# Attention stage: GpSimd's long instructions in another place in each round, and another order of VectorE's work

### What does this kernel compute?

```python
def attn(x, ...):                       # x is the layernormed input, per batch 256 x 256
    q, k, v = proj(wq, bq), proj(wk, bk), proj(wv, bv)
    q_fft, k_fft, v_fft = rfft(q), rfft(k), rfft(v)
    attn_fft = abs(q_fft * freq_mod * conj(k_fft * freq_mod))
    attn = softmax(irfft(attn_fft))     # over time
    out = irfft(rfft(attn) * v_fft) @ wo.T + bo
    h = x + out
    return layernorm(h) * ln_gamma + ln_beta
...
    r = decay * r + kt * vt             # xattn: here kt = vt = the context's row
...
x = x + attn(_layernorm(x), ...)
x = x + xattn(_layernorm(x), ctx, ctx, ...)
x = x + ffn(_layernorm(x), ...)
```

### Which lines change?

On GpSimd, the squares of the context move from the end of a round to the start of the next one, the first layernorm's `rstd` comes right behind them, and the addition of `beta` and the copy `ln_x` follow only after VectorE has written `em_lo` and `en_pair`; the second layernorm's `rstd` ends the round, and the work on batch i-2 that stood in round i-1 now stands in round i. On VectorE, the statistics of the next batch (`stats1`, `spread1`) move ahead of `em_lo`, the statistics of the attended batch (`attended_spread`) move behind `gs` and `zrow`, and `pm_lo`/`pn_lo` now stand between the centring (`tt`) and the residual. No instruction is added or dropped in a round.

```diff
--- before.py
+++ after.py
@@ -317,34 +317,55 @@
                     pool.wait_ge(ln1_ve, i + 1)
                     nc.gpsimd.tensor_tensor(rstd1[:, :], ve1[:, :], mhalf[:, :], ALU.pow).then_inc(ln1_rstd, 1)
 
-                def body(i, front, back, ahead):
+                def added_beta(j):
+                    nc.gpsimd.tensor_tensor(resid[:, j], resid[:, j], beta[:, :].rearrange("p (o e) -> p o e", o=1).broadcast_to([P, SB, E]), ALU.add).then_inc(bx_ready, 1)
+
+                def deviation2(j):
+                    pool.wait_ge(ln2_aggr, (j + 1) * 2)
+                    pool.sem_inc(waited, 1)
+                    nc.gpsimd.tensor_scalar(ve2[:, :], mv2[:, :, 1], EPS, None, ALU.add).then_inc(ln2_ve, 1)
+                    pool.wait_ge(ln2_ve, j + 1)
+                    nc.gpsimd.tensor_tensor(rstd2[:, :], ve2[:, :], mhalf[:, :], ALU.pow).then_inc(ln2_rstd, 1)
+
+                def squares(j, first):
+                    if first:
+                        pool.wait_ge(ctx_loaded, 16 * (KB + len(later_cols)))
+                    else:
+                        pool.wait_ge(sums_ready, j * KB)
+                    nc.gpsimd.tensor_tensor(sq[:, :, :], ctx_all[:, :, j, :], ctx_all[:, :, j, :], ALU.mult).then_inc(sq_ready, 1)
+
+                def body(i, front, back, ahead, end):
+                    if end:
+                        squares(i - 2, isinstance(i, int) and i == 2)
+                    if ahead:
+                        deviation1(i + 1)
+                    if back:
+                        pool.wait_ge(e_lo_ready, i * 2)
+                    if end:
+                        added_beta(i - 2)
                     if front:
                         pool.wait_ge(xn_ready, (i + 1) * 2)
                         if not isinstance(i, int) or i > 0:
                             pool.wait_ge(h_ready, i)
                         nc.gpsimd.tensor_copy(ln_x[:, i % LN_RING], xn[:, :, :]).then_inc(xn_saved, 1)
-                    if ahead:
-                        deviation1(i + 1)
-                    if back:
-                        j = i - 1
-
-                        nc.gpsimd.tensor_tensor(resid[:, j], resid[:, j], beta[:, :].rearrange("p (o e) -> p o e", o=1).broadcast_to([P, SB, E]), ALU.add).then_inc(bx_ready, 1)
-                        pool.wait_ge(ln2_aggr, (j + 1) * 2)
-                        pool.sem_inc(waited, 1)
-                        nc.gpsimd.tensor_scalar(ve2[:, :], mv2[:, :, 1], EPS, None, ALU.add).then_inc(ln2_ve, 1)
-                        pool.wait_ge(ln2_ve, j + 1)
-                        nc.gpsimd.tensor_tensor(rstd2[:, :], ve2[:, :], mhalf[:, :], ALU.pow).then_inc(ln2_rstd, 1)
-                        pool.wait_ge(ctx_loaded, 16 * (KB + len(later_cols)))
-                        if not isinstance(j, int) or j > 0:
-                            pool.wait_ge(sums_ready, j * KB)
-                        nc.gpsimd.tensor_tensor(sq[:, :, :], ctx_all[:, :, j, :], ctx_all[:, :, j, :], ALU.mult).then_inc(sq_ready, 1)
+                    if end:
+                        deviation2(i - 2)
                 deviation1(0)
                 pool.wait_ge(w_hi, len(hi) + 1)
                 for name in lo:
                     every = tuple([slice(None)] * len(shape[name]))
                     nc.gpsimd.tensor_tensor(lo[name][every], raw[name], hi[name][every], ALU.subtract).then_inc(w_lo, 1)
                 pool.wait_ge(rows_loaded, 16 * NROWS)
-                program(body, pool)
+                body(0, True, False, True, False)
+                body(1, True, True, True, False)
+                body(2, True, True, True, True)
+                with pool.Fori(3, B - 1) as i:
+                    body(i, True, True, True, True)
+                body(B - 1, True, True, False, True)
+                body(B, False, True, False, True)
+                squares(B - 1, False)
+                added_beta(B - 1)
+                deviation2(B - 1)
 
             @block.scalar
             def _(act):
@@ -475,6 +496,8 @@
                     dve.wait_ge(y_done, j + 1)
                     dve.wait_ge(xn_saved, j + 1)
                     nc.vector.tensor_tensor(hh[:, :, :].rearrange("p k e -> p (k e)"), bank[7][:, :], ln_x[:, j % LN_RING].rearrange("p k e -> p (k e)"), ALU.add).then_inc(h_ready, 1)
+
+                def attended_spread(j):
                     dve.wait_ge(h_ready, j + LN_RING)
                     for k in range(SB):
                         nc.vector.bn_stats(st2[:, k, :], hh[:, k, :]).then_inc(ln2_stats, 1)
@@ -483,11 +506,12 @@
                     for k in range(SB):
                         nc.vector.bn_aggr(mv2[:, k, :], st2[:, k, :]).then_inc(ln2_aggr, 1)
 
-                def residual(j):
-
+                def centred(j):
                     dve.wait_ge(ln2_aggr, j * 2 + 2)
                     for k in range(SB):
                         nc.vector.scalar_tensor_tensor(tt[:, k, :], hh[:, k, :], mv2[:, k, 0:1], gamma[:, :], ALU.subtract, ALU.mult).then_inc(t_ready, 1)
+
+                def residual(j):
                     dve.wait_ge(t_ready, j * 2 + 2)
                     dve.wait_ge(ln2_rstd, j + 1)
                     dve.wait_ge(bx_ready, j + 1)
@@ -504,6 +528,9 @@
                     if front:
                         dve.wait_ge(fx_copied, i + 1)
                         nc.vector.tensor_tensor(fxt_lo[:, :, :].rearrange("p k f -> p (k f)"), bank[0][:, :], fxt_hi[:, :, :].rearrange("p k f -> p (k f)"), ALU.subtract).then_inc(fx_lo_ready, 1)
+                    if ahead:
+                        stats1(i + 1)
+                        spread1(i + 1, False)
                     if back:
                         dve.wait_ge(e_ready, j * 4 + 4)
                         nc.vector.tensor_tensor(em_lo[:, :], em[:, :], em_hi[:, :], ALU.subtract).then_inc(e_lo_ready, 1)
@@ -516,9 +543,8 @@
                         nc.vector.tensor_tensor(gs[:, :, :].rearrange("p k f -> p (k f)"), bank[5][:, :], vs[:, :, :].rearrange("p k f -> p (k f)"), ALU.mult).then_inc(g_ready, 1)
 
                         nc.vector.tensor_copy(zrow[:, :], bank[5][0:1, 0:E]).then_inc(zrow_ready, 1)
-                    if ahead:
-                        stats1(i + 1)
-                        spread1(i + 1, False)
+                    if end:
+                        attended_spread(i - 2)
                     if back:
                         dve.wait_ge(z_turned, j + 1)
                         nc.vector.reciprocal(rz[:, :], bank[4][:, 0:KB]).then_inc(rz_ready, 1)
@@ -533,12 +559,13 @@
                     if ahead:
                         layernorm1(i + 1, False)
                     if end:
-                        residual(i - 2)
+                        centred(i - 2)
                     if front:
                         dve.wait_ge(p_ready, i * 4 + 4)
                         nc.vector.tensor_tensor(pm_lo[:, :], pm[:, :], pm_hi[:, :], ALU.subtract).then_inc(p_lo_ready, 1)
                         nc.vector.tensor_tensor(pn_lo[0:1, :], pn[:, :], pn_hi[0:1, :], ALU.subtract).then_inc(p_lo_ready, 1)
                     if end:
+                        residual(i - 2)
                         decayed_sums(i - 2)
 
                 body(0, True, False, True, False)
@@ -548,6 +575,8 @@
                 body(B - 1, True, True, False, True)
                 body(B, False, True, False, True)
                 attended(B - 1)
+                attended_spread(B - 1)
+                centred(B - 1)
                 residual(B - 1)
                 decayed_sums(B - 1)
```

### What did one profiled run look like?

The page is one execution under the profiler, slowest core; times in us unless marked ns, Lnnn a source line. Parts: engine busy times, 40 slices in busy tenths (PEclk is TensorE's granted clock), DMA queues, the critical chain, the costliest instruction groups (busy, mean ns, idle before and its releaser), DMA issues. The chain is left out here.

```text
span 1040.5 us, 24997 instructions
## 1 busy us (share of the span) xinstructions
PE 899.4 (86%) x8969; PEld 781.6 (75%) x8969; DVE 675.0 (65%) x1955; ACT 383.7 (37%) x885; POOL 308.9 (30%) x368
## 2 busy tenths in 40 slices
PE   1869999999899999999999951995599999998884
PEld 0657777777677887888887751995599999998874
DVE  6548888888645677777776547564256555655884
ACT  1435556555222333333333220332144444442221
POOL 4114333444301001001010004777222222206773
PEclk8889999999989999999999765998699999998997
DMA  4398000000110100100100002222244444323553
GB/s 150 92 340 374 20 20 20 20 10 20 52 42 2 43 23 22 40 20 20 40 12 23 12 22 84 102 100 97 94 150 133 151 132 151 102 81 111 152 151 82
DMA packets 68494, 86.17 MB, mean 83 GB/s; under 512 B 8891, under 2 KB 60495, under 8 KB 67151
## 3 DMA queue, kind: packets, MB, share of 16 engines
q1 hardware_dynamic: 50788, 57.51, 17.0%
q0 software_dynamic: 6144, 16.79, 5.2%
q10 hardware_dynamic: 11498, 11.03, 3.2%
HBM read 43.22 MB, written 37.88 MB: 78 GB/s over the span
## 5 line engine op out<-in xcount | busy, mean ns | idle before, releaser
L1022 PEld LDWEIGHTS bank<-blend_hi,a_part 128*128 128x128 f16 x3072 | 106.7, 97 | 57.1 <-DVE blend_hi L840 46.8
L931 ACT ACTIVATE state<-bank 128x32 f32<-128x32 f32 x256 | 50.6, 198 | 209.5 <-PE bank L1022 207.1
L1022 PE MATMUL bank<-blend_hi,a_part 128*128 128x16 f16 x3072 | 116.8, 170 | 8.4 <-DVE blend_hi L840 8.2
L840 DVE TENSOR_TENSOR blend_hi<-gate,state 128x32 f16<-128x32 f32 x256 | 49.2, 192 | 86.4 <-ACT state L931 86.0
L1622 POOL DMA_INDIRECT picked_rows<-expert_out,slot_rank x64 | 64.2, 1002 | 64.2 <-POOLq L1440 45.0
L1324 POOL DMA_INDIRECT dispatched<-tok,slot_rank x64 | 65.6, 1024 | 29.0 <-issue 19.2
L760 POOL TENSOR_SCALAR ve_in<-mv_in 128x2 f32<-128x2 f32 x16 | 3.5, 219 | 233.3 <-DVE mv_in L799 233.3
L1581 DVE TENSOR_TENSOR slots_x_lo<-bank,slots_x_hi 128x512 fp32r<-128x512 f32 x40 | 27.7, 692 | 57.4 <-ACT slots_x_hi L1537 57.4
L1022 PE MATMUL bank<-blend_lo,a_part 128*128 128x16 f16 x1024 | 64.3, 171 | 0.0
L571 PE MATMUL bank<-fwd,xn 128*128 128x256 f32 x128 | 35.5, 425 | 23.9 <-DVE xn L432 23.9
L843 DVE TENSOR_TENSOR blend_lo<-blend,blend_hi 128x32 f16<-128x32 f32 x256 | 49.2, 192 | 8.9
(11 more groups left out here) (271 smaller groups left out, 2797.1 us busy)
## 6 DMA issues: line engine op xcount, KB each, us to landing
dispatched<-zeros SPq DMA_DIRECT2D x10, 1024.0 KB, 16.0
tok<-dispatched SPq DMA_DIRECT2D x40, 256.0 KB, 2.6
expert_out<-tok ACTq DMA_DIRECT2D x40, 256.0 KB, 2.2
resid<-in_x SPq DMA_DIRECT2D x16, 256.0 KB, 2.7
tok<-in_ctx_t SPq DMA_DIRECT2D x2, 2048.0 KB, 11.7
x_after_attention<-resid SPq DMA_DIRECT2D x16, 256.0 KB, 2.1
resid<-x_after_attention SPq DMA_DIRECT2D x16, 256.0 KB, 2.7
tok<-xf SPq DMA_DIRECT2D x16, 256.0 KB, 2.4
```

The source lines that it names most:

```text
L840: nc.vector.tensor_tensor(blend_hi[:, :, :], gate[q][:, :, t, :], before, ALU.mult).then_inc(hi_ready, 1)
L931: nc.scalar.activation(state[q][:, :, t, :], acc[q][:, :, t, :], ACT.Tanh, scale=1.0 / (A_UP * UP)).then_inc(tanh_done, 1)
L1022: last = nc.tensor.matmul(acc[q][:, m, t, :], a_part[i][:, k, m * P:(m + 1) * P], operand[:, k, :], start=False, stop=False, skip_group_ch ...
```

### What were the times without the change?

| | before |
|---|---|
| median of 3 runs | 1041.34 us (1038.62 to 1043.12) |
| the profiled execution: its time, its span | 1042.58 us, 1040.5 us |
| busy in the whole span: PE, DVE, ACT, POOL | 86%, 65%, 37%, 30% |
| one round, 130.43 to 144.71 us: length | 14.28 us |
| busy in that round: PE, DVE, ACT, POOL | 13.22, 12.09, 8.20, 5.44 us |
| granted TensorE clock in that round | 1.00 of full speed |
| busy at 60 to 130.43 us (70.43 us): PE, DVE, POOL | 58.65, 50.84, 24.55 us |

### What happened to the run time?

The edit saved 1.5% of the run time.

| | before | after |
|---|---|---|
| median | 1041.05 us (4 runs) | 1025.25 us (4 runs, 1023.52 to 1026.78) |
| ratio, 95% interval | | 0.985 (0.9825 to 0.9874) |
| the profiled execution: span | 1040.5 us | 1024.8 us |
| end of the load of the context (start of GpSimd's first squares) | 68.90 us | 67.91 us |
| from there to the fourth transform, which waits for it | 4.33 us | 4.74 us |

The kernel is 1.5% faster. The span of the profiled execution is 15.7 us shorter, and the table holds 15.3 of it: 0.99 because the load ended earlier in this execution, -0.41 on the way from there to the transform, 1.01 in the round behind the stall, 157.14 - 144.78 = 12.36 in the eleven rounds after it, 1.36 in the drain (what follows the last transform of the stage). The rest of the program differs by 0.4 us.

The account below looks back on a forecast made before the run. TensorE and ScalarE's exponentials were to bound the attention round once VectorE left the path; 0.37 + 0.23 + 0.24 = 0.84 us over about 12 steady rounds gives 10 us, so 1031 us, range 1025 to 1038 (8 times in 10).

Parts of the forecast that it names:

- three waits for VectorE: Attention stage's steady rounds: TensorE idles for `xn`, `pn_lo` and `gs`, about 1.1 us a round; the change acts on all.
- `xn` sooner by 2.0 us: VectorE's round: `xn` ends 0.61 + 0.97 + 0.47 = 2.0 us sooner; the transform's 0.37 us wait goes.
- ScalarE's exponentials: Steady attention rounds: with VectorE off the path, these and TensorE bound the round, so only 0.84 us is gained.
- The wait for `gs`: TensorE's product with `gs`: the statistics leave the way to `gs`, so its 0.23 us a round goes.
- The wait for `pn_lo`: TensorE's 0.48 us a round: `pm_lo` comes 0.9 us sooner, half the wait counted (0.24), ScalarE's square roots standing before.
- The stall for the context: TensorE's 8.2 us wait for `xn` while the context loads: stays, since the squares still stand ahead of an `rstd`.
- The round behind the stall: Attention round after the context load: not singled out, counted among about 12 steady rounds gaining 0.84 us each.
- The other side: GpSimd's 1.27 us `beta` and copy lengthen `hh`, `gs`: some 1 us a round, 1050 us; slower by over 0.5%: 0.06.
- The drain: End of the attention stage: gains or loses less than 1 us.

### Why was the prediction right, and where it was too small?

**The main cause.** The two new orders together bring VectorE's results ahead of TensorE. In each steady round TensorE had three waits for VectorE: 0.37 us for `xn`, 0.48 for `pn_lo`, 0.23 for `gs`, 1.08 in all. All three are gone, and the round went from 14.28 to 13.16 us, with TensorE busy for 13.06 of them: its idle time in a round fell from 1.06 to 0.10 us. Eleven such rounds give 12.4 of the 15.7 us that the profiled execution became shorter. The prediction had this mechanism and forecast 10 us (1031 us, range 1025 to 1038); 1025.25 us was measured, at the range's lower end. That it lies inside is partly luck: two of the four runs took less than 1025 us.

**`xn` sooner by 2.0 us, of which only the wait of TensorE is gained: right.** From the start of `gs` to the end of `xn` VectorE took 6.38 us before (140.02 to 146.40) and 4.32 us after (134.44 to 138.76), 2.06 less. That TensorE then sets the round was shown by lengthening the way to `xn` by 1.3 us: the steady round stayed at 13.16 us. The prediction named ScalarE's exponentials beside TensorE as what would bound the round; TensorE alone does, and its idle time that is left is put down to `fxt_lo` of VectorE (0.09 us in a round).

**Both engines' orders are needed.** GpSimd's order alone made the kernel 0.34% slower (`xn` short, but 2.5 us of waiting for the copy), VectorE's alone 1.45% slower (`xn` waits 2.5 us for its `rstd` and collides with `beta`). Together, the early statistics let GpSimd finish `rstd1` and then the long instructions while VectorE is at work ahead of `mag`.

**The wait for `gs`, which was to go with the statistics ahead of it: right.** With the attended batch's statistics back ahead of `gs` TensorE waited 0.42 us for it in each round, a round took 13.65 us and the kernel 1032.75 us.

**The wait for `pn_lo`: mis-sized, for a wrong reason.** The prediction counted half of it, 0.24 us in a round, from `pm_lo` standing ahead of the residual. The whole 0.48 went. With `pm_lo` put back behind the residual the round stayed at 13.16 us and the kernel took 1026.07 us, so the move gave nothing that can be measured: `pn_lo` was ready 0.29 us before TensorE came to its product, as it is in the changed kernel (141.62 and 141.90 us), because both times it follows ScalarE's square roots. What removed the wait is that `xn` ends 1.6 us ahead of the transform, so that TensorE comes to that product later: behind the end of `xn`, `pn_lo` is ready even later than before (2.86 us, and 2.47 before). This is 0.24 x 11 = 2.6 us of the 5.7 by which the forecast gain was too small.

**The stall for the context: it stayed, as forecast, but grew, which the prediction put at nothing.** TensorE stands idle there, so everything between the end of the load and the transform counts in full, once. It was 4.33 us before and is 4.74 now: `xn` is 0.94 us shorter, but `beta` (1.27 us) now stands ahead of the copy that `xn` waits for. With `beta` started only behind the second product of `mag`, it was 3.52 us (69.16 to 72.68); with 1.3 us of work added ahead of `xn`, 6.03 us. That the load ended 0.99 us sooner in the profiled execution is chance: in the nine profiles it ended between 67.64 and 69.18 us, in no order of the kernels.

**The round behind the stall: counted as one like the others, nearly right.** From transform to transform it went from 16.07 to 15.06 us, 1.01 us gained, where 0.84 was counted. It is longer than the steady rounds in both kernels, mainly because its transform, behind 8 to 9 us of idle TensorE, took 3.78 us at a granted clock of 0.50 of full speed (1.2 GHz), where a steady one takes 1.89 us at 1.00 (2.4 GHz). From `xn` to `xn` the same round is 2.53 us shorter; the other 1.5 us are the lead that VectorE wins over TensorE there, and no time. With 1.3 us of work added ahead of `xn` this round took 1.28 us longer from `xn` to `xn`, and 15.05 us from transform to transform.

**The other side, that `beta` and the copy would lengthen `hh` and `gs` as they had lengthened `xn`: did not come.** `hh` and `gs` read PSUM and one SBUF tile; beside `beta` (1.32 us) and the copy they took 0.69 us each, the same as in the first rounds with GpSimd idle.

**The drain: under-sized.** The prediction allowed it less than 1 us. From the last transform to the recurrence it gained 1.36 us, of which the lead of `xn` is a part: from the last `xn` it is 0.77. No run takes its parts apart.

### What carries over to other kernels?

A wait of the limiting engine for a side engine is worth what the limiting engine idles, not what the side engine saves: here 2.06 us were saved on the way to `xn`, and the round became 1.12 us shorter, the waits for `pn_lo` and `gs` included. Where the limiting engine itself stands idle for a load, everything between that load and its next instruction counts in full, so look at what an order puts there (here `beta`). Count rounds on the limiting engine: counted on the side engine, the round behind the stall seemed to gain 2.53 us, and it was 1.01. And an order on one engine can be good only with the other's: try the halves before trusting either.

### What did the runs show of the hardware?

The collision of VectorE and GpSimd was not shared between them: one of the two paid all of it. Before, `beta` began at 144.65 us, with VectorE idle, and took 1.27 us, as long as in the changed kernel at 69.90 us, where VectorE waits; `xn`, from 144.71, took 1.69 us instead of 0.72 and ended 0.48 us after `beta`. With `beta` started while VectorE was in a row of instructions, `xn` kept 0.72 us, and `beta` ended 1.13 us after the last of that row both times: at 153.49 against 152.36 us (2.37 us long, started behind the second product of `mag`), and at 155.61 against 154.48 (3.02 us long, started behind `mag`). This fits that it got to work only once VectorE had paused. In the second of these kernels `beta` began once, behind the stall, with VectorE idle (70.18 us), and there it kept 1.27 us and `xn`, from 70.37 us, took 1.55. The Trainium skill, page "SBUF — State Buffer", section "SBUF: two separate sides", says of the port pair that both engines use: "The shared pair is an **exclusive lock**, not a bandwidth split". The trace agrees: beside each other, either `xn` took 1.69 us and `beta` 1.27, or `xn` 0.72 and `beta` 3.02. That GpSimd stayed out across several VectorE instructions that followed without a pause is read from these two runs only.
